# Extra expert slots of half a block, and the first expert layer's variance taken from the layer norm

**Profile.** The page is one execution under the profiler, slowest core; times in us unless marked ns, Lnnn a source line. Parts: engine busy times, 40 slices in busy tenths (PEclk is TensorE's granted clock), DMA queues, the critical chain, the costliest instruction groups (busy, mean ns, idle before and its releaser), DMA issues.

```text
span 4081.0 us, 85487 instructions
## 1 busy us (share of the span) xinstructions
PE 3795.8 (93%) x25410; PEld 2800.5 (69%) x25410; DVE 2736.1 (67%) x7231; ACT 2795.7 (69%) x6309; POOL 2135.3 (52%) x3037
## 2 busy tenths in 40 slices
PE   3479999999999999999999999979999999999998
PEld 3346777777777777777777777768677677777765
DVE  5645777777777777777777777753675666666653
ACT  2356777777777777777777777745566666666765
POOL 1206777777777777676767676760321312303345
PEclk8679999999999999999999999989999999999999
DMA  4362000000000000000000000048656656566575
GB/s 117 116 188 74 20 25 20 20 24 21 22 23 20 24 21 20 24 21 23 22 20 24 21 20 25 19 175 278 198 182 191 197 185 193 189 197 196 168 200 125
DMA packets 348642, 372.44 MB, mean 91 GB/s; under 512 B 37600, under 2 KB 310096, under 8 KB 346448
## 3 DMA queue, kind: packets, MB, share of 16 engines
q1 hardware_dynamic: 315136, 325.35, 25.9%
q0 software_dynamic: 17408, 22.04, 2.2%
q10 hardware_dynamic: 15952, 23.29, 1.6%
HBM read 282.17 MB, written 88.41 MB: 91 GB/s over the span
## 4 chain that ended last, share of the span: by engine, by line
PE 73%; DVE 10%; ACT 6%; issue 3%; POOL 0%; DMA 0%; ACTq 0%; DVEq 0%; SPq 0%; POOLq 0%
PE psum L1370 13%; PE psum L1309 8%; PE psum L2246 6%; PE psum L1387 6%; PE psum L2229 3%; PE psum L2231 3%; PE psum L2230 3%; PE psum L1403 3%; PE psum L1355 2%; ACT at_high L1229 2%; DVE at_low L1116 2%; PE psum L1435 2%; PE psum L1372 2%; PE psum L2241 2%; PE psum L1379 2%
## 5 line engine op out<-in xcount | busy, mean ns | idle before, releaser
L1370 PE MATMUL psum<-at_qk 128*128 128x256 f32 (+1 forms) x2048 | 914.2, 528 | 6.9
L1108 DVE TENSOR_REDUCE at_nmax<-psum 128x2 f32<-128x256 f32 (+1 forms) x1024 | 562.3, 549 | 516.5 <-PE psum L1372 516.5
L1229 ACT ACTIVATE at_high<-psum 128x256 f16<-128x256 f32 (+1 forms) x1024 | 512.6, 501 | 369.4 <-PE psum L1387 369.4
L1220 ACT ACTIVATE at_prob<-psum,at_nmax 128x128 f32<-128x128 f32 (+1 forms) x2048 | 752.0, 427 | 2.9 <-DVE at_nmax L1108 2.8
L1116 DVE SCALAR_TENSOR_TENSOR at_low<-psum,at_high 128x256 f16<-128x256 f32 (+1 forms) x1024 | 566.9, 554 | 92.0 <-ACT at_high L1229 44.6
L1387 PEld LDWEIGHTS psum<-eye,at_prob 128*128 128x128 f32 x3072 | 367.4, 141 | 229.6 <-issue 126.9
L1049 POOL TENSOR_TENSOR at_k_sin<-at_k_tok,sin 128x128 f32<-128x128 f32 x256 | 116.7, 456 | 759.6 <-ACT at_k_tok L1234 759.6
L1387 PE MATMUL psum<-eye,at_prob 128*128 128x128 f32 x3072 | 502.8, 273 | 0.0
L1777 POOL DMA_INDIRECT d_rows<-stage,mo_idx x256 | 261.8, 1023 | 320.7 <-DVE mo_idx L2081 231.8
L1840 ACT ACTIVATE mo_yT<-psum,mo_wf 128x512 f32<-128x512 f32 x168 | 116.0, 690 | 399.1 <-PE psum L2246 396.1
L1403 PE MATMUL psum<-at_vals,at_high 128*128 128x99 bf16 x3072 | 370.3, 210 | 1.9 <-DVE at_low L1116 1.9
(11 more groups left out here) (287 smaller groups left out, 9689.1 us busy)
## 6 DMA issues: line engine op xcount, KB each, us to landing
mo_wr<-d_w SPq DMA_DIRECT2D x168, 768.0 KB, 4.2
mo_row<-d_rows SPq DMA_DIRECT2D x104, 272.0 KB, 4.6
mo_wf<-d_w SPq DMA_DIRECT2D x168, 132.0 KB, 4.3
stage<-d_rows SPq DMA_DIRECT2D x8, 2176.0 KB, 11.1
d_o<-at_o SPq DMA_DIRECT2D x128, 128.0 KB, 1.9
mo_o_tok<-d_o ACTq DMA_DIRECT2D x12, 1024.0 KB, 8.2
d_w<-mo_parts SPq DMA_DIRECT2D x16, 768.0 KB
d_vs<-se_vals SPq DMA_DIRECT2D x8, 1056.0 KB, 5.9
```

The costliest lines, as they stand in the source:

```text
L1108: nc.vector.tensor_reduce(nmax[:, u, :], S[u % 2][:, 0:2 * unit_keys(u)].rearrange("p (a k) -> p a k", a=2), AX.X, ALU.max, negate=True).t ...
L1220: last = nc.scalar.activation(prob[:, u % 2, k * n:(k + 1) * n], S[u % 2][:, k * n:(k + 1) * n], ACT.Exp, bias=nmax[:, u, k:k + 1])
L1229: nc.scalar.activation(high[:, u % 2, 0:n], PT[u % 2][:, 0:n], ACT.Copy, scale=WEIGHT_SCALE).then_inc(high_ready, 1)
L1370: nc.tensor.matmul(out, qk[:, h, t * P:(t + 1) * P], qk[:, base:base + h + 2:h + 1, 0:n], start=True, stop=False)
```

**Starting point.**

| what | before |
|---|---|
| median of the timed runs | 4079.25 us (4077.82 to 4083.96) |
| profiled execution: its own time, its span | 4082.97 us, 4081.0 us |
| busy share of the span: PE, DVE, ACT, POOL | 93%, 67%, 69%, 52% |
| busy from 2900 to 3090 us (190 us, expert phases): PE, DVE, ACT | 182.03, 117.25, 117.93 us, clock 0.96, DMA share 0.60 at 193 GB/s |
| busy from 60 to 120 us (60 us, tokens): PE, DVE, ACT | 31.88, 44.41, 29.45 us, clock 0.70 |
| weights of one slot | `mo_wr` 768 KB and `mo_wf` 132 KB, landing 4.2 and 4.3 us after issue (medians) |
| rows of one block | `mo_row` 272 KB, landing 4.6 us after issue |
| highest rate in a slice of the span | 278 GB/s in the 40 slices, 339 GB/s from 2720 to 2780 us |

**Reference program.**

```python
def _layernorm(x, axis=-1, eps=1e-05):
    m = jnp.mean(x, axis=axis, keepdims=True)
    v = jnp.var(x, axis=axis, keepdims=True)
    return (x - m) / jnp.sqrt(v + eps)
...
L, E, H, F, K = (4, 4, 128, 512, 2)
EPS = 1e-05
def _moe_layer(x, rw, rb, g, b, w1, b1, w2, b2):
    logits = jnp.einsum('bsh,he->bse', x, rw) + rb
    probs = jax.nn.softmax(logits, axis=-1)
    vals, idx = jax.lax.top_k(probs, K)
    vals = vals / vals.sum(axis=-1, keepdims=True)
    mu = x.mean(axis=-1, keepdims=True)
    xc = x - mu
    xhat = xc * jax.lax.rsqrt((xc * xc).mean(axis=-1, keepdims=True) + EPS)
    xe = xhat[None] * g[:, None, None, :] + b[:, None, None, :]
    h = jax.nn.gelu(jnp.einsum('ebsh,ehf->ebsf', xe, w1) + b1[:, None, None, :], approximate=False)
    y = jnp.einsum('ebsf,efh->ebsh', h, w2) + b2[:, None, None, :]
    expert_out = x[None] + y
    comb = jnp.einsum('bsk,bske->bse', vals, jax.nn.one_hot(idx, E, dtype=x.dtype))
    return jnp.einsum('bse,ebsh->bsh', comb, expert_out)
```

**Change tried.** An extra slot covers half a block (2 tiles, 256 tokens): its rows, its matmuls' moving columns, its activations and its VectorE operations are all half as wide, while the weights that it loads are the same. The plan is now computed over the 16 halves of a phase (which experts each half needs); the two experts with full slots are those that are needed by most halves of a block, found by comparing the four experts' counts pairwise, where before they were the first two that the block needs. There are still 5 extra slots in each phase. In `tokens` the mean and variance of the normalized tokens, which the first expert layer needs, are no longer summed up from them: the mean is set to zero, and the variance is `var / (var + eps)` of the layer norm's own variance.

```diff
@@ -52,6 +52,8 @@
 NPHASES = 2 * LAYERS
 GTILES = TILES // 2
 GBLOCKS = GTILES // CHUNK
+HALF = CHUNK // 2
+GHALVES = GTILES // HALF
 PAIRS = [(0, 1), (0, 2), (0, 3), (1, 3), (1, 2), (2, 3)]
 CLASSES = len(PAIRS)
 HOLDS = [(0, 1, 2), (0, 3, 4), (1, 4, 5), (2, 3, 5)]
...
-                wait(act, mom_step, 5 * i)
-                nc.scalar.activation(xsq[:], xn[:], ACT.Square).then_inc(xsq_ready, 1)
...
+                nc.vector.scalar_tensor_tensor(vscaled[:], var[:], -LN_EPS, rstd[:], ALU.add,
+                                               ALU.mult).then_inc(scaled, 1)
+                dve.wait_ge(scaled, i + 1)
+                nc.vector.tensor_tensor(st.mv[:, ds(i * GT, GT), 1], vscaled[:], rstd[:], ALU.mult)
...
-            def moments(i):
-
-                nc.vector.reduce_sum(mom[:, 0, :], xn[:], axis=AX.X).then_inc(mom_step, 1)
-                dve.wait_ge(xsq_ready, i + 1)
-                nc.vector.reduce_sum(mom[:, 1, :], xsq[:], axis=AX.X).then_inc(mom_step, 1)
-                dve.wait_ge(mom_step, 5 * i + 2)
-                nc.vector.tensor_scalar(st.mv[:, ds(i * GT, GT), 0], mom[:, 0, :], 1.0 / C, None,
-                                        ALU.mult).then_inc(mom_step, 1)
-                nc.vector.tensor_tensor(msq[:], mom[:, 0, :], mom[:, 0, :], ALU.mult).then_inc(mom_step, 1)
-                dve.wait_ge(mom_step, 5 * i + 4)
-                nc.vector.scalar_tensor_tensor(vsq[:], msq[:], -1.0 / C, mom[:, 1, :], ALU.mult,
-                                               ALU.add).then_inc(mom_step, 1)
-                dve.wait_ge(mom_step, 5 * i + 5)
-                nc.vector.tensor_scalar(st.mv[:, ds(i * GT, GT), 1], vsq[:], 1.0 / C, None, ALU.mult)
-
...
-                moments(i)
                 rope(i, s)
...
+            nc.vector.memset(st.mv[:, :, 0], 0.0)
...
+    def tiles_of(n):
+
+        return HALF if real(n) < 0 else CHUNK
+
+    def cols_of(s):
+
+        return tiles_of(block_of(s)[0]) * P
+
...
                 m = phase(n)
                 g, b = m % 2, real(n)
                 wait(sp, xh_ready, n - 2)
+                w = tiles_of(n)
                 if b < 0:
-                    b = planned(g, 2 * GBLOCKS + EXTRAS + n % GROUPS_OF, GBLOCKS - 1)
-                src = d_rows[ds(b * CHUNK + g * GTILES, CHUNK)]
-                sp.dma_start(row[n % 3][:], src.rearrange("t p c -> p t c")).then_inc(row_in[n % 3], 16)
+                    b = planned(g, 2 * GBLOCKS + EXTRAS + n % GROUPS_OF, GHALVES - 1)
+                src = d_rows[ds(b * w + g * GTILES, w)]
+                sp.dma_start(row[n % 3][:, 0:w], src.rearrange("t p c -> p t c")).then_inc(row_in[n % 3], 16)
 
...
                 act.wait_ge(xh_ps, n + 1)
-                nc.scalar.activation(xhT[n % 2][0][:], TR, ACT.Copy).then_inc(xhT_high, 1)
+                nc.scalar.activation(xhT[n % 2][0][:, 0:tiles_of(n) * P], TR[:, 0:tiles_of(n) * P], ACT.Copy).then_inc(xhT_high, 1)
 
...
+                w = cols_of(s)
                 for f in range(FT):
                     act.wait_ge(up_ps, FT * s + f + 1)
...
-                        nc.scalar.activation(h[:, f, :], U[f], ACT.Gelu, bias=bias)
-                        nc.scalar.activation(hs[0][:, s % 2, f, :], U[f], ACT.Gelu, bias=bias).then_inc(h_ready, 1)
+                        nc.scalar.activation(h[:, f, 0:w], U[f][:, 0:w], ACT.Gelu, bias=bias)
+                        nc.scalar.activation(hs[0][:, s % 2, f, 0:w], U[f][:, 0:w], ACT.Gelu, bias=bias).then_inc(h_ready, 1)
                     else:
...
+                w = tiles_of(n)
                 if b < 0:
                     j = n % GROUPS_OF
-                    nc.vector.tensor_tensor(prod[:, 0], x[:, :, COL_SHARE:COL_SHARE + EXPERTS],
-                                            extra_of[g][:, j:j + 1, :].to_broadcast([P, CHUNK, EXPERTS]),
+                    nc.vector.tensor_tensor(prod[:, 0, 0:w], x[:, 0:w, COL_SHARE:COL_SHARE + EXPERTS],
+                                            extra_of[g][:, j:j + 1, :].to_broadcast([P, w, EXPERTS]),
                                             ALU.mult).then_inc(prod_ready, 1)
                     dve.wait_ge(prod_ready, n + 1)
-                    nc.vector.reduce_sum(c[:, 0], prod[:, 0], axis=AX.X).then_inc(share_ready, 1)
+                    nc.vector.reduce_sum(c[:, 0, 0:w], prod[:, 0, 0:w], axis=AX.X).then_inc(share_ready, 1)
                 else:
                     for k in range(2):
...
                     nc.vector.reduce_sum(c[:], prod[:], axis=AX.X).then_inc(share_ready, 1)
-                for t in range(CHUNK):
+                for t in range(w):
                     last = nc.vector.tensor_scalar(xh[:, t, :], x[:, t, 0:C], x[:, t, COL_MEAN:COL_MEAN + 1],
...
+                nc.vector.tensor_tensor(xhT[n % 2][1][:, 0:w], TR[:, 0:w], xhT[n % 2][0][:, 0:w], ALU.subtract).then_inc(xhT_ready, 1)
...
-                nc.vector.tensor_tensor(hs[1][:, s % 2], h[:], hs[0][:, s % 2], ALU.subtract).then_inc(h_low, 1)
+                w = cols_of(s)
+                nc.vector.tensor_tensor(hs[1][:, s % 2, :, 0:w], h[:, :, 0:w], hs[0][:, s % 2, :, 0:w], ALU.subtract).then_inc(h_low, 1)
 
...
                                                 2 * GBLOCKS + EXTRAS + n % GROUPS_OF + 1],
-                                        min_val=0, max_val=GBLOCKS - 1)
-                    nc.vector.tensor_tensor(z[:], Y.rearrange("p (t c) -> p t c", c=C), bcast(c[:, 0], C),
-                                            ALU.mult).then_inc(y_taken, 1)
+                                        min_val=0, max_val=GHALVES - 1)
+                    w = HALF
+                    nc.vector.tensor_tensor(z[:, 0:w], Y[:, 0:w * C].rearrange("p (t c) -> p t c", c=C),
+                                            bcast(c[:, 0, 0:w], C), ALU.mult).then_inc(y_taken, 1)
                     dve.wait_ge(y_taken, s + 1)
-                    home_of = stage[g][:, ds(at * CHUNK, CHUNK), 0:C]
-                    nc.vector.tensor_tensor(home_of, home_of, z[:], ALU.add).then_inc(extra_added, 1)
+                    home_of = stage[g][:, ds(at * w, w), 0:C]
+                    nc.vector.tensor_tensor(home_of, home_of, z[:, 0:w], ALU.add).then_inc(extra_added, 1)
                 else:
...
-                shape = [P, CLASSES, GBLOCKS]
-                lo = table[:, 0:GBLOCKS].unsqueeze(1).to_broadcast(shape)
-                hi = table[:, GBLOCKS:2 * GBLOCKS].unsqueeze(1).to_broadcast(shape)
-                nc.vector.tensor_tensor(first[:], bcast(bounds[:, 0:CLASSES], GBLOCKS), lo, ALU.max)
-                after(nc.vector.tensor_tensor(behind[:], bcast(bounds[:, 1:CLASSES + 1], GBLOCKS), hi, ALU.min))
+                shape = [P, CLASSES, GHALVES]
+                lo = table[:, 0:GHALVES].unsqueeze(1).to_broadcast(shape)
+                hi = table[:, GHALVES:2 * GHALVES].unsqueeze(1).to_broadcast(shape)
+                nc.vector.tensor_tensor(first[:], bcast(bounds[:, 0:CLASSES], GHALVES), lo, ALU.max)
+                after(nc.vector.tensor_tensor(behind[:], bcast(bounds[:, 1:CLASSES + 1], GHALVES), hi, ALU.min))
                 after(nc.vector.tensor_tensor(there[:], behind[:], first[:], ALU.is_gt))
...
                 after(last)
-                nc.vector.tensor_copy(rank[:, 1], need[:, 0])
-                after(nc.vector.tensor_tensor(rank[:, 2], need[:, 0], need[:, 1], ALU.add))
-                after(nc.vector.tensor_tensor(rank[:, 3], rank[:, 2], need[:, 2], ALU.add))
+                sides = need[:].rearrange("p e (b h) -> p e b h", h=2)
+                after(nc.vector.tensor_tensor(weight[:], sides[:, :, :, 0], sides[:, :, :, 1], ALU.add))
+                pairs = {}
+                for j in range(EXPERTS):
+                    for e in range(j + 1, EXPERTS):
+                        pairs[j, e] = len(pairs)
+                        last = nc.vector.tensor_tensor(beats[:, pairs[j, e]], weight[:, j], weight[:, e], ALU.is_ge)
+                after(last)
+
+                def beat(j, e):
+                    return beats[:, pairs[j, e]]
+
+                against = [(beat(0, 1), ALU.add, beat(0, 2), ALU.add, beat(0, 3)),
+                           (beat(0, 1), ALU.subtract, beat(1, 2), ALU.subtract, beat(1, 3)),
+                           (beat(0, 2), ALU.add, beat(1, 2), ALU.subtract, beat(2, 3)),
+                           (beat(0, 3), ALU.add, beat(1, 3), ALU.add, beat(2, 3))]
+                for e, (x0, op0, x1, op1, x2) in enumerate(against):
+                    last = nc.vector.tensor_tensor(sums[:, e], x0, x1, op0)
+                after(last)
+                for e, (x0, op0, x1, op1, x2) in enumerate(against):
+                    last = nc.vector.tensor_tensor(lost[:, e], sums[:, e], x2, op1)
+                after(last)
+                nc.vector.tensor_scalar(rank[:, 0], lost[:, 0], -1.0, 3.0, ALU.mult, ALU.add)
+                nc.vector.tensor_scalar(rank[:, 1], lost[:, 1], 2.0, None, ALU.add)
```

(95 more changed lines are left out.)

5 lines of the change are left out of this document (2 added, 3 removed).

**Outcome.** New time over old: 0.9771, so faster.

The changed kernel takes 3987.62 us (median of 4 runs, 3984.21 to 3990.87), the kernel before 4081.47 us in the same runs: a ratio of 0.9771, with a 95% interval of 0.9754 to 0.9788, 94 us less. The profiled execution has a span of 3984.5 us.

What follows compares the result with a forecast made beforehand. TensorE was taken to set the pace in the expert phases. The terms summed as 4079 - 128 + 15 - 13 = 3953 us; with some lost at the seams the forecast was 3960 us, range 3930 to 4000.

Steps and rivals of the forecast that it cites:

- TensorE's columns in the extra slots: Expert phases: halved moving columns take an extra slot from 7.4 to about 4.2 us, saving 128 us over 40 slots.
- the seams between half and full slots: Where half slots meet full ones: some time lost, so the 3953 us sum became a forecast of 3960 us.
- ScalarE comes close but does not bind: Extra slots: GELU 430 to 500 ns at 256 columns, eight operations 3.5 to 4 us, the three engines close together.
- The prefetch of rows and weights holds: Extra slots: 900 KB of weights plus 136 KB rows at about 250 GB/s, so prefetch should nearly hold.
- The tokens: Token stage: without the sums, normalization starts 1.9 us earlier a group, bounded by GpSimd's power; some 13 us saved.
- The price of the longer plan: Slots 8 and 9: some twenty small VectorE operations, part of their 4 us stopping TensorE in seven phases; 15 us with prefetch.

**Why the prediction was right, and where it was off.**

The forecast was 3960 us with a range to 4000, and 3987.6 us were measured, where the kernel before took 4081.5: the direction and the main mechanism held, and the losses were sized too small. The words used below: a phase works on half of the tokens and has 21 slots, numbered 0 to 20, of which 0 to 4 are the extra ones; the distance behind a slot is the time from the start of its output on ScalarE to that of the next slot.

**The main cause: TensorE's columns in the extra slots. Right.** The forecast took 3.2 us off each of 40 extra slots, 128 us, and lost some 7 us of that at the seams between half and full slots. Three extra slots took 3.96 us each after the change (7.4 us each before), with TensorE busy without a gap at a granted clock of 1.00. Extra slots and their edges came out 119 us shorter (115.4 us between outputs, 3.5 us up to the first). With the matmuls of these slots put back to 512 columns, and all else of the change left in, the kernel took 4081.08 us, 93.5 us more, and 100 of the 115 us between outputs were back. So halved matmul columns are the main cause of the 94 us; the shorter rows, transposes, GELUs and VectorE operations gave the other 15 us of that stretch.

**ScalarE comes close but does not bind. Right.** A GELU was estimated at 430 to 500 ns for 256 columns and measured 478. The eight operations of a slot were put at 3.5 to 4 us, which was too much, since they overlap (they start some 0.36 us apart): ScalarE was busy 3.04 to 3.43 us in slots of 3.66 to 4.34 us.

**The prefetch of rows and weights holds. Right.** Some 250 GB/s were expected; 301 and 341 GB/s were moved in two of three slots, at 0.93 and 0.98 of the DMA engines' time, and TensorE did not wait in them. In and right behind the extra slots of all phases it waited ahead of an `up` for 1.4 us in sum.

**The tokens: right in mechanism, and nearly in size, in part by luck.** The forecast had 13 us, bounded by a power (the reciprocal root of the variance) on GpSimd. With the variance change alone the kernel took 4068.15 us beside 4081.09, 13 us less, with an interval of 8.6 to 19.6. In the traces the seven groups gave only 9 to 10 us: the power bounds the gain of a group at 1.4 us and not at the 1.9 us that were expected, because it took 2.10 us where it had taken 1.64.

**The price of the longer plan: the step that failed.** The forecast had some twenty small VectorE operations, and "part of their 4 us in seven phases" stopping TensorE, 15 us with all that the prefetch loses. The operations were counted well: in slot 8, where the needs of the half blocks and the ranking of the experts are computed, 17 more of them held VectorE for 4.34 us instead of 2.15. But behind them on VectorE stands the low part of the next block's transposed rows, which is taken from the PSUM buffer into which TensorE next turns a finished block, so TensorE waits for it. It had not waited there; now it waited 2.2 to 2.3 us in each of six phases, and behind the stop its granted clock averaged 0.52 to 0.68 over 5.2 us. So 2.2 us more on VectorE cost 3.7 us in three phases and 5.4 us in three others, 27 us in all (the seventh phase has the same longer plan but turns no finished block there, and lost nothing): not a part of the added time but about twice as much. By the mean clock over these distances (0.75 and 0.85, where it was 1.00 before) some 15 of the 27 us are the lowered clock. With the ranking and the rest of the plan moved to later slots, and no operation left out, the kernel took 3962.28 us, 25 us less: that is the term. The forecast also left out that the same plan is made once ahead of the join with `x`, where the stretch from the first matmul to the first expert matmul went from 118.0 to 122.5 us; with the variance change alone it stayed at 117.7.

**A loss that the forecast did not name: cover.** Behind slot 5 the distance grew, 11.5 us over the phases. VectorE's 5.5 us of router work for the next phase (shares and classes) did not change, but TensorE still does narrow work of the last extra slots in slot 5, is through sooner, and waits 2.5 to 2.6 us for the next block's normalization, where it had waited 1.8. With the matmuls put back to 512 columns it waited 2.0 to 2.1 us. With shares and classes two slots later, behind full slots, and the plan spread too, this distance fell to 6.7 us from 9.7 to 11.3; that kernel as a whole took 4006.63 us, since the scatter of the rows came later too and the weights were queued behind a wait for it.

**Gains that nobody forecast.** The other distances came out 9.6 us shorter. Of this 3.7 us lie behind slot 10, where a wait of 3.0 us, the same before and after, was followed by a higher granted clock (0.87 over the distance instead of 0.75 to 0.77); with the plan spread it was 0.76 again. Without these gains the time would have been some 3997 us, just inside the range. The losses, 39 us behind slots 5 and 7, were more than twice the 15 us allowed for them, so that the forecast held by the width of its range and in part by luck.

**The clock behind a stop.** In the second phase the granted clock was 0.56 from 3000.50 to 3004.40 us, behind the idle 2.53 us of slot 5's stop; in the third it was 1.00 behind 2.54 us of idle time, in the same place of the phase. TensorE in the third phase, then busy time of the two stretches (length, busy us, at the end granted clock, DMA share, GB/s; the first has TensorE alone, the second all engines, TensorE first):

```profile
3142.18 0.66 PE L2243 MATMUL psum<-eye,mo_xh 128*128 128x128 f32 x4 [2.54 <-DVE mo_xh L1930]
```

```profile
3000.50:3004.40 3.90, 3.90 (x14) 0.56 0.58 217
```

```profile
3142.20:3147.40 5.20, 5.20 (x28) 4.43 (x29) 3.75 (x9) 3.75 (x7) 0.00 (x0) 1.00 0.44 165
```

That is the difference between 11.3 and 9.7 us behind slot 5; four of the seven phases had the one and three the other. The lower level is 1.2 GHz, the upper 2.4. The Trainium skill, page "TensorE: Matmul & The Clock Gate", section "HAM oscillation — how this bites in real kernels", tells of waits that put the clock back to half and leave the work behind them slow; the second phase agrees, the third shows that a like wait need not do it. No run here separates what decides between the two.

**What to carry to other kernels.**

Where TensorE is busy without a gap, columns that are taken from it come back nearly in full for as long as the other engines' work still fits; here 7.4 us a slot went to 3.96 for half the columns. What the longer stretch had covered until then shows up right behind it, so check which serial work of another engine (a plan, a routing) stands ahead of an operation that TensorE waits for, and spread it over slots with slack. Price such a stop with the clock behind it: here 2.2 us more on VectorE became 3.7 to 5.4 us. When work is moved later, follow its consumers to the queue that issues the next loads: one late wait there holds everything behind it.

**What was not expected of the hardware.**

All six stops of 2.2 to 2.3 us behind slot 7 were followed by 5.2 us at a mean granted clock of 0.52 to 0.68. Of the seven stops of 2.5 to 2.6 us behind slot 5, four were followed by 0.67 or 0.68 over 5.2 us and three by 1.00, so the same stop cost 1.6 us more in one phase than in another; the seven stops of 1.8 us there in the kernel before were all followed by 1.00. The DMA engines ran at 0.98 of their time, 341 GB/s, over a slot of 4.34 us without a wait of TensorE. GpSimd's power on 128x8 elements took 1.63 or 1.64 us in each of the last seven groups before the change and 2.07 to 2.10 us in each of them after it, with the same shape (1.67 us in the first group of both); why, no run here shows.
